# A four-layer transformer chain: one token load moved up a beat, two row loads moved behind a norm, and the key loads of three contexts split from their stores

### Which function is being tuned?

```python
# L0: adaptive norm, attention in windows of 128 (16 heads of 16), top-16 cross attention, SwiGLU
qkv = roll(norm(x) @ w_qkv + b_qkv, -64);  x += gate * (window_attention(qkv) @ w_so + b_so)
k, v = split(ctx @ w_kv + b_kv)                            # ctx: (2, 77, 256)
x += gate * (top16_attention(norm(x) @ w_q + b_q, k, v) @ w_co + b_co)
x += gate * (silu(a) * b @ w_m2 + b_m2)                    # a, b = split(norm(x) @ w_m1 + b_m1)
# L1: three experts with a router and a gate, evidence from 64 prototypes
x += sigmoid(...) * ((sum_e p_e * expert_e(concat)) @ out_w + out_b)
# L2: full attention with rotary tables and a mask, cross attention to ctx (masked keys), GELU MLP
# L3: full attention, cross attention to norm(ctx) with its own k and v, GELU MLP
```

### What does the change do?

`Context` no longer rests three beats and loads its keys; a new stage `ContextLoads` of two beats does the loads and stands later in each of the three phases (behind the queries of batch 1, in the next phase behind a norm, behind "n6"). Its body is the old loop. In the second phase the request for x[1] comes one of five beats sooner. In the third, the norm of batch 1 stands ahead of the two stages that only load constant rows (`early(0, "so")` and `early(1, "v")`).

```diff
@@ class Context, sync
                     st_parts[c].also("all", (k, B - 1, 2))
-                yield from rest(3)
+
+        class ContextLoads(Stage):
+            beats = 2
+
+            def __init__(self, context):
+                self.key, self.masked = context.key, context.masked
+
+            def sync(self, sp):
                 for b in range(B):
                     for c in range(CC):
                         sp.wait_ge(*st_parts[c][self.key, c])
                     sp.e.dma_start(kx_stack[b][0:ROWS, :, :], kx_dram[b].rearrange("(h d) r t -> (d r) h t", d=D)).then_inc(
...
@@ phases
+        loads0, loads2, loads3 = ContextLoads(context0), ContextLoads(context2), ContextLoads(context3)
...
-            ([mods["L0"]], [early(0, "v")] + of(0, "n1", "k", "q") + [begin_win] + of(0, "v"), [Rest(3), LoadTokens(1), Rest(1)]),
-            (of(0, "win"), [early(0, "so"), early(1, "v")] + of(1, "n1", "k") + [context0] + of(1, "q", "v"),
+            ([mods["L0"]], [early(0, "v")] + of(0, "n1", "k", "q") + [begin_win] + of(0, "v"), [Rest(2), LoadTokens(1), Rest(2)]),
+            (of(0, "win"), of(1, "n1") + [early(0, "so"), early(1, "v")] + of(1, "k") + [context0] + of(1, "q") + [loads0] + of(1, "v"),
...
-            (of(0, "self2"), of(1, ("e", 1, "n"), ("e", 1)) + [v_high2] + of(1, "n4", "k2", "q2", "v2") + [query_rows, early(0, "so2")],
+            (of(0, "self2"), of(1, ("e", 1, "n")) + [loads2] + of(1, ("e", 1)) + [v_high2] + of(1, "n4", "k2", "q2", "v2") + [query_rows, early(0, "so2")],
...
-             + [ctx_norm, context3, v_late] + of(1, "n6") + [early(1, "mlp2")] + of(1, "mlp2", "n7", "k3", "q3") + [early(1, "v3")] + of(1, "v3") + [rows_so], [load_l3m, Rest(8)]),
+             + [ctx_norm, context3, v_late] + of(1, "n6") + [loads3] + [early(1, "mlp2")] + of(1, "mlp2", "n7", "k3", "q3") + [early(1, "v3")] + of(1, "v3") + [rows_so], [load_l3m, Rest(8)]),
```

### What did one profiled run look like?

How to read it: one execution, slowest core, us unless ns; L and a number is a source line. 1 busy time by engine, 2 the same in 40 slices (tenths; PEclk the granted TensorE clock), 3 DMA queues, 4 the chain that set the end, 5 groups by cost and what they waited for, 6 DMA issues and landing times.

```text
span 2839.9 us, 37247 instructions
## 1 busy us (share of the span) xinstructions
PE 2407.8 (85%) x13127; PEld 1236.9 (44%) x13127; DVE 1741.0 (61%) x5398; ACT 1281.1 (45%) x2434; POOL 337.2 (12%) x350
## 2 busy tenths in 40 slices
PE   6688678878897989999888899988889888899668
PEld 2465334444554444554444445442234332234335
DVE  5555856575334575558766566657676677775343
ACT  2334434443221314545435555545656646666334
POOL 3001333233020100000200000000000010010201
PEclk8789788889998989999989999999999999999879
DMA  4556231000000130000422100033120132110110
GB/s 154 161 133 191 89 100 61 17 25 5 4 8 30 56 73 12 12 24 24 144 62 56 38 16 12 25 121 99 38 45 12 40 111 76 29 27 12 54 50 15
DMA packets 150927, 160.66 MB, mean 57 GB/s; under 512 B 33391, under 2 KB 120258, under 8 KB 150476
## 3 DMA queue, kind: packets, MB, share of 16 engines
q1 hardware_dynamic: 150740, 158.28, 19.4%
HBM read 97.39 MB, written 60.19 MB: 55 GB/s over the span
## 4 chain that ended last, share of the span: by engine, by line
PE 64%; DVE 18%; ACT 6%; DMA 5%; issue 4%; POOL 2%; SPq 2%; ACTq 0%; POOLq 0%; DVEq 0%
PE bank L1151 9%; PE bank L1662 8%; PE bank L1123 7%; PE bank L1098 7%; PE bank L1683 5%; PE bank L1127 3%; PE bank L2137 3%; PE bank L1584 3%; PE bank L756 3%; DVE max L1224 3%; DVE bank L1221 2%; PE bank L2314 2%; ACT work L1165 2%; PE bank L2139 2%; PE bank L683 2%
## 5 line engine op out<-in xcount | busy, mean ns | idle before, releaser
L1165 ACT ACTIVATE work<-bank 128x512 f32<-128x512 f32 (+1 forms) x1216 | 701.6, 597 | 584.5 <-PE bank L1127 259.8
L1221 DVE CUSTOM_DVE_ANT_0 bank<-bank,weights 128x512 f32<-128x512 f32 x512 | 349.5, 702 | 186.1 <-PE bank L1098 184.7
L1224 DVE TENSOR_REDUCE max<-bank 128x1 f32<-128x512 f32 x512 | 340.5, 685 | 132.8 <-PE bank L1098 130.7
L1098 PE MATMUL bank<-k_stack,q_stack 97*128 97x512 bf16 x896 | 358.9, 403 | 62.5 <-DVE max L1221 31.1
L1123 PE MATMUL bank<-q_stack,k_stack 99*128 99x512 bf16 x896 | 344.7, 387 | 11.6 <-ACT work L1165 10.0
L1662 PE MATMUL bank<-hT,weights 128*128 128x512 f32 x512 | 265.1, 620 | 12.5 <-ACT work L1708 6.1
L1127 PEld LDWEIGHTS bank<-ident_b,weights 128*128 128x128 bf16 x2048 | 159.1, 98 | 118.9 <-issue 9.8
L1098 PEld LDWEIGHTS bank<-k_stack,q_stack 97*128 97x128 bf16 x896 | 89.3, 100 | 264.1 <-DVE max L1221 104.4
L1127 PE MATMUL bank<-ident_b,weights 128*128 128x128 bf16 x2048 | 199.7, 219 | 0.0
L1683 PE MATMUL bank<-weights,work 128*128 128x256 f32 x768 | 196.4, 384 | 0.0
L756 PE MATMUL bank<-hT,weights 128*128 128x512 f32 x288 | 158.3, 648 | 12.6 <-ACT hT L717 9.5
(11 more groups left out here) (242 smaller groups left out, 3645.4 us busy)
## 6 DMA issues: line engine op xcount, KB each, us to landing
q_stack<-parts_q SPq DMA_DIRECT2D x60, 384.0 KB, 3.9
parts_q<-parts SPq DMA_DIRECT2D x46, 384.0 KB, 2.6
k_stack<-parts_k SPq DMA_DIRECT2D x40, 384.0 KB, 4.8
weights<-parts_q SPq DMA_DIRECT2D x36, 384.0 KB, 3.8
parts_q<-parts SPq DMA_DIRECT2D x46, 256.0 KB, 2.9
parts_k<-parts SPq DMA_DIRECT2D x24, 384.0 KB, 2.5
parts_k<-parts SPq DMA_DIRECT2D x24, 256.0 KB, 2.9
weights<-in_L_e_w SPq DMA_DIRECT2D x12, 512.0 KB, 5.7
```

Of the source, the lines that this page charges most:

```text
L1098: m = pe.e.matmul(bank.ap[:, :], self.q(g)[0:MAX_ROW, h, qt * P:(qt + 1) * P], k_stacks[self.key, g].ap[0:MAX_ROW, h, half * BLK:(half + 1 ...
L1165: ac.e.activation(p.ap[0:self.nk, :], banks[self.key, "exp", g, i].ap[0:self.nk, :], ACT.Exp).then_inc(*probs.tick((self.key, g, i)))
L1221: ve.e.tensor_tensor_reduce(bank[:, :], bank[:, :], mask_bias[:, qt, half * BLK:(half + 1) * BLK], 1.0, -3.4e38, ALU.add, ALU.max, to).the ...
L1224: ve.e.tensor_reduce(to, bank[:, :], AX_X, ALU.max).then_inc(*maxima.tick((self.key, g, i)))
```

### How fast was the old version?

| | |
|---|---|
| median of 3 runs | 2840.01 us |
| profiled execution | 2841.16 us, span 2839.9 us |
| PE busy | 2407.8 us (85%) |
| DVE busy | 1741.0 us (61%) |
| ACT busy | 1281.1 us (45%) |
| mean granted TensorE clock | 0.920 |
| chain that ended last | PE 64%, DVE 18%, ACT 6%, DMA 5%, issue 4%, SPq 2% |

### What did the forecast say?

In the first 200 us, transfers and SyncE's in-order queue were taken to set the pace, with neither PE nor DVE full. Terms of 9 + 4 + 1 = 14 us gave 2826 us, expected between 2814 and 2840.

### Faster or slower?

Change in run time: -0.45%.

| | before | after |
|---|---|---|
| median of 20 runs | 2849.65 us | 2835.77 us |
| lowest to highest | 2838.67 to 2862.81 us | 2828.80 to 2842.41 us |
| profiled execution | 2841.16 us, span 2839.9 us | 2837.74 us, span 2836.4 us |
| PE, DVE busy | 2407.8, 1741.0 us | 2421.4, 1740.3 us |
| mean granted clock of the profile | 0.920 | 0.916 |

The ratio is 0.9955, 95% interval 0.9944 to 0.9967: 12.8 us less (9.4 to 16.0) on 2849.65 us. The two spans differ by 3.5 us only. The profiled execution of before lies near the bottom of its 20 runs, that of after above the middle of its own, so a subtraction of the two profiles is read by stretches and not as a total.

What follows compares the result with a forecast made beforehand.

Steps and rivals of the forecast that it cites:

- the tokens: Batch 1's token request, moved to about 61 us: first maximum at about 75.3 us, 9 us saved of DVE's 12.70 us wait.
- the first context: Stores from 136.47 us: max_parts write issued at about 143.5 us, still behind them in transfer; 4 of PE's 7.80 us saved.
- the clock: Less idle time may keep the clock higher, about 1 us.
- the later contexts: Key loads of the later two contexts, moved likewise: nothing counted.
- The norm's place: Norm two beats earlier: adds little, since row loads have far to go before they are used.
- The strongest way to no gain: Tokens share engines with query stores and stack loads, key loads precede next stacks: 9 and 4 us return; 2844 us with further wait.

### Why was the prediction right in sign and size, and where it missed?

The forecast was 14 us less by three terms (9 for the tokens, 4 for the first context, 1 for the clock) and nothing for the later contexts. Measured were 12.8 us less (ratio 0.9955, interval 0.9944 to 0.9967). There is luck in how close the two numbers are: in the profiles the first 225 us gave more than 14 us (with both terms of this stretch changed 16.9 and 20.3 us, in two profiles), and a part of it did not arrive at the end.

**The main cause is the earlier token request.** With it alone the kernel takes 2834.03 us against 2843.18 us, ratio 0.9962 (0.9946 to 0.9977), which is 10.8 us. Before, the tokens of batch 1 were asked for at 71.85 us, behind six loads of the stacks (the keys and queries that the score matmuls read) in SyncE's order, and DVE, which runs its order strictly too, stood for 12.70 us on the statistics of batch 1 while the scores of batch 0 waited for their maximum. Now the request goes out at 60.23 us, the statistics are done before the scores begin, and the first maximum runs at 74.61 us instead of 84.55 us. The forecast was 9 us of those 12.70, and this term was right. The maximum came 9.94 us sooner, of which 1.88 us were there already at the start of the query stores in front of the request; counted from that start, it came after 27.76 to 29.64 us in five profiles with the old place of the request and after 18.86 to 19.70 us in three with the new one. That not all of the 12.70 us are won was right too, as the next limit is the start of the scores at 73.99 us, 5.5 us behind the issue of their second stack load (68.47 us).

**The first context was undersized.** The context's keys are stored to DRAM and read back. The step said that SyncE's standstill of 6.9 us, between these stores and their read-back, goes away, but that the next small write (the parts of the maxima) queues behind the same stores, so that 4 of TensorE's 7.80 us are saved. For this wait the mechanism and the size were right: with the key loads of the first context alone moved, the write leaves at 143.62 us at once, and TensorE still waits 4.55 us, 3.25 us less; over eight profiles the wait is 7.80 to 9.13 us with the loads in their old place and 4.39 to 5.04 us with them moved. But the stretch gained 7.3 us in that kernel's trace, and its runs 5.7 us (ratio 0.998, 0.9966 to 0.9994). From the first write of the maxima of batch 0's window attention to the 13th pair of them, five profiles without the moved loads take 132.2 to 135.3 us and three with them 123.1 to 125.2 us, so the term of 4 us was about 9. What the step left out is the neighbourhood: the twelve stores no longer go out in one block of 6.98 us but in three and nine, with another small write between them, and a second wait of 2.50 us went too. The matmuls behind the long wait also ran faster, 4.99 us instead of 7.40 for the same ones, at a clock of 0.83 instead of 0.51 in the 10 us around them.
The Trainium skill's page "DMA: Bandwidth & Descriptors", section "Two DMAs through the same engine are not ordered", says that within one queue of one engine descriptors start in order. The trace fits this: the small write takes 7.4 us from issue to use right behind nine context stores, and 4.2 us once they have landed. Whether it waited for its turn or was slowed by sharing the engines is not shown.

**The clock.** In the first 225 us of the profile before, the mean granted clock is 0.83; in the same work of the profile after it is 0.88, and PE's busy time for the same 1087 matmuls falls from 156.99 to 154.35 us. Those 2.64 us do not confirm the 1 us of the forecast: 1.1 us of them (34.86 against 33.75 us) lie in front of the query stores, ahead of the moved request, and over eight profiles the mean clock of this work is 0.83 to 0.89 with the old place of the request and 0.84 to 0.90 with the new one. The level was 0.50 from 75 to 83 us in both, behind an idle time of TensorE of 5.00 us before and 5.65 us after, but from 83 to 103 us it was 0.59 before and 0.85 after.
The Trainium skill's page "TensorE: Matmul & The Clock Gate", section "Part 1: The HAM clock gate", says that an idle array runs at 1.2 GHz and a busy one at 2.4 GHz. The trace agrees: in the kernel before the clock was at the lower level, 0.50, right behind the wait for the stacks, and at the upper, 1.00, from 103 to 125 us, where TensorE was busy for 18.85 of 22.00 us.

**The norm's place** was forecast to add little. Token request, norm and first context together give 15.6 us less (2830.43 us, ratio 0.9945, 0.9926 to 0.9963); the request and the first context alone add up to 16.5 us. So nothing shows, within a few microseconds; the stretch from the first to the 13th pair takes 125.1 us and 123.1 us in the two kernels with the norm moved and 125.2 us in the one with the key loads alone.

**The other step that missed is "for the later two contexts I count nothing".** These are four loads of 231 KB each, where the forecast spoke of six small ones elsewhere. With only these key loads moved the kernel takes 2851.77 us against 2843.18 us, ratio 1.0021 (1.0005 to 1.0038), 6.0 us more. That this is where a part of the 15.6 us went is not shown: 15.6 - 6.0 = 9.6 us agrees with the 12.8 us measured, but so does 15.6 alone, as the two intervals (0.9926 to 0.9963 and 0.9944 to 0.9967) overlap. The profile of the kernel without the later contexts' edit is 16.9 us ahead of before at 225 us and 10.8 us at 2329 us, and that of the kernel with all edits 20.3 and 10.4 us, so the first lost 6.1 us on the way without that edit, where the second lost 9.9 us with it. What speaks for the edit is the phase of L3's attention of batch 0. Between two writes that all kernels have in common it takes 397.4 to 400.9 us in four profiles that leave the phase alone and 404.4 to 408.6 us in the four that change it. The mechanism is not shown. Two empty beats in the place of the loads lengthen this phase too (404.9 us), but not the median (ratio 1.0001, 0.9984 to 1.0017), and the third context's loads moved with the number of beats kept give 404.4 us and a ratio of 1.0012 (0.9996 to 1.0029). So neither the longer lane nor the moved loads are shown to be the cause. The second context was not tried by itself; in the stretch that holds its moved loads the two kernels that move them (864.8 and 864.9 us) lie among the six that do not (859.0 to 869.2 us).

**The strongest way to no gain** was that the tokens hold up the query stores and stack loads, and the key loads the next attention's stacks. The first does not show: from the start of the query stores to the first scores it is 17.52 to 19.35 us in five profiles with the late request and 18.24 to 19.08 us in three with the early one. The second happened, but small: TensorE waits 1.08 us for a stack at the start of the next attention, where it did not wait before, and from the last six query stores to that attention's first write of maxima it is 20.97 to 21.64 us with the key loads between and 20.44 us without. That is 0.5 to 1.2 us and not 4.

**The absolute time** was forecast from a median of three runs, 2840.01 us. Over 20 runs the kernel before has a median of 2849.65 us. This is why 2826 us is 10 us under the measured 2835.77 us while the difference is off by 1.2 us only.

### What carries over to other kernels?

In a kernel whose queues run in order, look for a load whose request stands behind transfers that are needed no sooner, and for an engine that waits on it while work behind that wait is ready; what can be won is the time until the next input of that ready work arrives, not the whole wait. Split a store from its read-back, so that the issuing queue never stands on a landing, but count the small transfers behind the stores: they wait in the transfers instead. Make such a split only where a wait ends on it in the trace; the same edit at two places where no wait of TensorE on a transfer ended cost 6.0 us together (1.4 to 10.8).

### What did the runs show that was not expected?

- Profiles of the same code differ: from the first write of L2's attention to the first of L3's, the code before and the code with the request moved alone are the same, and this stretch took 859.0 us in one profile and 865.3 us in the other, and up to 869.2 us in a third with the same code there. A loss of 6 to 10 us between two single profiles, as seen here behind 1049 us, is no more than a hint until several kernels show it.
- The phase of L3's attention of batch 0 was 4 to 11 us longer (404.4 to 408.6 us against 397.4 to 400.9 us) in the profiles with edits that add no work to any engine, one of them two empty beats. TensorE's busy time in it was 346.6 to 351.3 us without these edits and 350.5 to 356.0 us with them, for nearly the same matmuls.
- Key loads that went out just ahead of the next attention's stack loads delayed it by 0.5 to 1.2 us (20.97 to 21.64 us against 20.44 us in each of five profiles).
